# Adding halves of gathered rows on GpSimd, between the gathers of a recommender kernel

### What does this kernel compute?

```python
# e: (2048, 32, 64), the looked-up rows; kernels: (496, 64, 64)
II, JJ = np.triu_indices(32, k=1)
z = jnp.sum(e, axis=-1)
outer = jnp.einsum('bpd,pde,bpe->bp', e[:, II, :], kernels, e[:, JJ, :])
h = jnp.concatenate([z, outer, dense_ctx], axis=1)      # (2048, 544)
h = jnp.maximum(h @ W_top1 + b_top1, 0.0)
h = jnp.maximum(h @ W_top2 + b_top2, 0.0)
y = h @ W_top3
```

### What was edited?

Each landed gather is added half to half by GpSimd, 64 numbers to 32, in a new ring x_fold, four gathers behind the one that is issued. VectorE sums the 32 that are left, once a stage, at groups given by a new table SUM_AT, about one stage later than before. The gathers' wait for products is gone; a gather's ring place is now free when transposed and added, and an x_fold place when VectorE has summed it. In the first quarter stages 6, 7 and 8 are transposed one group later. The transposes of the sums come at group 20. The output row y_sb now lies in h2_sb, with the waits that this needs.

```diff
 for _a in range(STAGES):
-    _g = 0 if _a < 3 else min(FIRST[_a] // GROUP - (_a > 5), (4 * _a - 7) // 3)
+    _g = min(FIRST[_a] // GROUP - (_a > 8), (4 * _a - 7) // 3) if _a > 2 else 0
     BEFORE.setdefault((0, _g), []).append(("x", 0, _a))
...
-    AFTER.setdefault((_q, 18), []).append(("s", _q, 0))
-AFTER.setdefault((0, NG - 1), []).append(("s", 0, 0))
+    AFTER.setdefault((_q, 20), []).append(("s", _q, 0))
+AFTER.setdefault((0, 20), []).insert(0, ("s", 0, 0))
+SUM_AT = {}
+for _q in range(NQ):
+    for _a in range(STAGES):
+        _g = NG * _q + 19 if _a == STAGES - 1 else min(FIRST[_a + 1] // GROUP, 17) if _q == 0 else group_of_stage(_q, _a + 1) + 1
+        SUM_AT.setdefault(divmod(_g, NG), []).append((_q, _a))
...
-            for G in range(NQ * STAGES):
+            def fold_x(k):
+                G, n = divmod(k, GATHERS)
                 q, a = divmod(G, STAGES)
-                if G >= GR:
+                t, f = divmod(n, 2)
+                pool.wait_ge(gather_landed[k % IN_FLIGHT], (k // IN_FLIGHT + 1) * 16)
+                if n == 0 and G >= GR:
+                    pool.wait_ge(x_summed, G - GR + 1)
+                nc.gpsimd.tensor_tensor(x_fold[:, G % GR, t, f, :], gathered[:, G % GR, t, f, 0:D // 2],
+                                        gathered[:, G % GR, t, f, D // 2:D], ALU.add).then_inc(x_folded, 1)
+
+            for k in range(NQ * STAGES * GATHERS):
+                G, n = divmod(k, GATHERS)
+                q, a = divmod(G, STAGES)
+                t, f = divmod(n, 2)
+                if k >= IN_FLIGHT:
+                    fold_x(k - IN_FLIGHT)
+                if n == 0 and G >= GR:
                     pool.wait_ge(tr_filled, place("x", *divmod(G - GR, STAGES)))
-                    pool.wait_ge(x_summed, G - GR + 1)
-                for n in range(GATHERS):
-                    t, f = divmod(n, 2)
-                    if q:
-
-                        pool.wait_ge(prod_ready, GROUP * (group_of_stage(q, a) - 3) + n)
-                    k = G * GATHERS + n
-                    if k >= IN_FLIGHT:
-
-                        pool.wait_ge(gather_landed[k % IN_FLIGHT], k // IN_FLIGHT * 16)
-                    col = ((q * STAGES + a) * 2 + f) * TILES + t
-                    nc.gpsimd.indirect_dma_start(
...
+                    pool.wait_ge(x_folded, (G - GR + 1) * GATHERS)
+                col = ((q * STAGES + a) * 2 + f) * TILES + t
+                nc.gpsimd.indirect_dma_start(
...
+            def sum_x(q, a):
+                G = q * STAGES + a
+                dve.wait_ge(x_folded, (G + 1) * GATHERS)
...
+                nc.vector.tensor_reduce(z_nat[:, q % 2, :, 2 * a:2 * a + 2], x_fold[:, G % GR, :, :, :],
+                                        axis=AX.X, op=ALU.add).then_inc(x_summed, 1)
...
             for q in range(NQ):
                 for g in range(NG):
-                    for what, h, n in BEFORE.get((q, g), ()):
-                        if what == "x":
-                            sum_x(h, n)
+                    for h, a in SUM_AT.get((q, g), ()):
+                        sum_x(h, a)
                     for d in range(GROUP * g, GROUP * (g + 1)):
                         product(q, d)
```

More of the change, by code:

```diff
@@ L62, in group_of_stage @@
 def group_of_stage(q, a):
-    return 18 + 32 * (q - 1) + 2 * a
+    return NG * (q - 1) + 18 + 2 * a
 for _a in range(STAGES):
-    _g = 0 if _a < 3 else min(FIRST[_a] // GROUP - (_a > 5), (4 * _a - 7) // 3)
+    _g = min(FIRST[_a] // GROUP - (_a > 8), (4 * _a - 7) // 3) if _a > 2 else 0
     BEFORE.setdefault((0, _g), []).append(("x", 0, _a))
@@ L102, in dlrm_tower @@
         gathered = sb("gathered", [P, GR, TILES, 2, D])
+        x_fold = sb("x_fold", [P, GR, TILES, 2, D // 2])
         prod = sb("prod", [P, PR, 2, QB])
@@ L109, in dlrm_tower @@
         h2_sb = sb("h2_sb", [P, H2 // P, QB])
-        y_sb = sb("y_sb", [1, QB])
+        y_sb = h2_sb[0:1, 0, :]
         idx = sb("idx", [P, NQ * F * TILES], i32)
@@ L135, in dlrm_tower @@
         reduced = sem("reduced")
+        x_folded = sem("x_folded")
         x_summed = sem("x_summed")
@@ L160, in _ @@
             pool.wait_ge(idx_loaded, 16)
-            for G in range(NQ * STAGES):
+            def fold_x(k):
+                G, n = divmod(k, GATHERS)
                 q, a = divmod(G, STAGES)
-                if G >= GR:
-                    pool.wait_ge(tr_filled, place("x", *divmod(G - GR, STAGES)))
-                    pool.wait_ge(x_summed, G - GR + 1)
-                for n in range(GATHERS):
-                    t, f = divmod(n, 2)
-                    if q:
-                        pool.wait_ge(prod_ready, GROUP * (group_of_stage(q, a) - 3) + n)
-                    k = G * GATHERS + n
-                    if k >= IN_FLIGHT:
-                        pool.wait_ge(gather_landed[k % IN_FLIGHT], k // IN_FLIGHT * 16)
-                    col = ((q * STAGES + a) * 2 + f) * TILES + t
-                    nc.gpsimd.indirect_dma_start(
-                        out=gathered[:, G % GR, t, f, :], out_offset=None, in_=tables[2 * (STAGES - 1 - a) + f],
-                        in_offset=bass.IndirectOffsetOnAxis(ap=idx[:, col:col + 1], axis=0),
-                    ).then_inc(gather_landed[k % IN_FLIGHT], 16)
+                t, f = divmod(n, 2)
[4 more added lines that the diff above has]
+                                        gathered[:, G % GR, t, f, D // 2:D], ALU.add).then_inc(x_folded, 1)
@@ new lines, in _ @@
+            for k in range(NQ * STAGES * GATHERS):
[5 more added lines that the diff above has]
+                if n == 0 and G >= GR:
+                    pool.wait_ge(tr_filled, place("x", *divmod(G - GR, STAGES)))
+                    pool.wait_ge(x_folded, (G - GR + 1) * GATHERS)
+                col = ((q * STAGES + a) * 2 + f) * TILES + t
+                nc.gpsimd.indirect_dma_start(
+                    out=gathered[:, G % GR, t, f, :], out_offset=None, in_=tables[2 * (STAGES - 1 - a) + f],
+                    in_offset=bass.IndirectOffsetOnAxis(ap=idx[:, col:col + 1], axis=0),
+                ).then_inc(gather_landed[k % IN_FLIGHT], 16)
@@ L181, in _ @@
+            for k in range(NQ * STAGES * GATHERS - IN_FLIGHT, NQ * STAGES * GATHERS):
+                fold_x(k)
         @block.sync
@@ L199, in _ @@
                     sp.wait_ge(tr_kept, place("y", q - 1, 0))
-                    sp.dma_start(out[:, (q - 1) * QB:q * QB], y_sb[:]).then_inc(y_stored, 16)
+                    sp.dma_start(out[:, (q - 1) * QB:q * QB], y_sb).then_inc(y_stored, 16)
             sp.wait_ge(y_ready, 1)
-            sp.dma_start(out[:, LAST * QB:NQ * QB], y_sb[:]).then_inc(y_stored, 16)
+            sp.dma_start(out[:, LAST * QB:NQ * QB], y_sb).then_inc(y_stored, 16)
             sp.wait_ge(y_stored, 16 * NQ)
@@ L220, in keep_h2 @@
                 act.wait_ge(tr_filled, place("h2", q, n))
+                if q and n == 0:
+                    act.wait_ge(y_stored, 16 * q)
                 nc.scalar.activation(h2_sb[:, n, :], tr[:], ACT.Relu, bias=b2_sb[:, n:n + 1]).then_inc(tr_kept, 1)
@@ L224, in keep_y @@
                 act.wait_ge(tr_filled, place("y", q, 0))
-                if q:
-                    act.wait_ge(y_stored, 16 * q)
-                nc.scalar.activation(y_sb[:], tr[0:1, :], ACT.Copy).then_inc(tr_kept, 1)
+                nc.scalar.activation(y_sb, tr[0:1, :], ACT.Copy).then_inc(tr_kept, 1)
             def keep_sums(q):
@@ L265, in _ @@
                                      bias=b1_sb[:, n:n + 1]).then_inc(h1_ready, 1)
+            act.wait_ge(y_stored, 16 * LAST)
             for n in range(H2 // P):
@@ L270, in _ @@
             act.wait_ge(y_summed, 1)
-            act.wait_ge(y_stored, 16 * LAST)
-            nc.scalar.activation(y_sb[:], tr[0:1, :], ACT.Copy).then_inc(y_ready, 1)
+            nc.scalar.activation(y_sb, tr[0:1, :], ACT.Copy).then_inc(y_ready, 1)
         @block.vector
@@ L279, in _ @@
             nc.vector.memset(sel[D:P, 31:32], 1.0).then_inc(consts_ready, 1)
[L280 to L288, removed]
             def product(q, d):
@@ L300, in product @@
                 nc.vector.tensor_tensor(prod[:, p % PR, :, :], m_ps[:, p % MR, :, :], other, ALU.mult).then_inc(prod_ready, 1)
+            def sum_x(q, a):
+                G = q * STAGES + a
+                dve.wait_ge(x_folded, (G + 1) * GATHERS)
+                if q >= 2 and a == 0:
+                    dve.wait_ge(tr_filled, place("s", q - 2, 0))
+                nc.vector.tensor_reduce(z_nat[:, q % 2, :, 2 * a:2 * a + 2], x_fold[:, G % GR, :, :, :],
+                                        axis=AX.X, op=ALU.add).then_inc(x_summed, 1)
             for q in range(NQ):
                 for g in range(NG):
-                    for what, h, n in BEFORE.get((q, g), ()):
-                        if what == "x":
-                            sum_x(h, n)
+                    for h, a in SUM_AT.get((q, g), ()):
+                        sum_x(h, a)
                     for d in range(GROUP * g, GROUP * (g + 1)):
```

(3 more changed lines are left out.)

### What does the profiler show before the change?

The page is one execution under the profiler, slowest core; times in us unless marked ns, Lnnn a source line. Parts: engine busy times, 40 slices in busy tenths (PEclk is TensorE's granted clock), DMA queues, the critical chain, the costliest instruction groups (busy, mean ns, idle before and its releaser), DMA issues.

```text
span 1028.7 us, 11896 instructions
## 1 busy us (share of the span) xinstructions
PE 890.4 (87%) x4608; PEld 309.7 (30%) x4608; DVE 641.8 (62%) x579; ACT 69.6 (7%) x113; POOL 485.0 (47%) x518
## 2 busy tenths in 40 slices
PE   0223588689999999999999999998999999999998
PEld 0101122223333333333333333333333333333333
DVE  0103257578787565777777575687787556688850
ACT  0000000000000010000000001000000001000001
POOL 5774735526665444555555454465556444500000
PEclk9956779989999999999999999999999999999999
DMA  9310100101111101111111010111111011100000
GB/s 347 104 26 17 26 14 19 21 9 23 21 22 21 19 13 20 18 20 21 22 21 20 17 18 18 19 21 19 20 21 23 15 19 17 19 2 1 1 1 0
DMA packets 19777, 28.20 MB, mean 27 GB/s; under 512 B 8901, under 2 KB 9413, under 8 KB 18825
## 3 DMA queue, kind: packets, MB, share of 16 engines
q0 software_dynamic: 16384, 16.81, 9.0%
q1 hardware_dynamic: 3336, 10.63, 2.8%
HBM read 27.40 MB, written 0.01 MB: 27 GB/s over the span
## 4 chain that ended last, share of the span: by engine, by line
PE 69%; issue 8%; another core or an unknown queue 6%; DVE 6%; POOL 6%; DMA 4%; ACT 0%; DVEq 0%; POOLq 0%
PE m_ps L386 34%; PE acc L398 20%; DVE prod L300 6%; POOL gathered L176 6%; PE tr L341 4%; DMA gathered<-in_tbl,idx 4%; PE tr L328 3%; PE m_ps L387 2%; PE tr L347 2%; PE m_ps L341 1%; PE tr L339 1%; PE m_ps L347 1%; PE tr L353 1%; DVE z_nat L287 1%
## 5 line engine op out<-in xcount | busy, mean ns | idle before, releaser
L300 DVE TENSOR_TENSOR prod<-m_ps,x_t 128x1024 f32<-128x1024 f32 x512 | 604.8, 1220 | 314.4 <-PE m_ps L387 181.2
L176 POOL DMA_INDIRECT gathered<-in_tbl,idx x512 | 484.3, 946 | 414.4 <-DVE prod L300 174.8
L386 PE MATMUL m_ps<-x_t,k_sb 64*128 64x512 f32 x1024 | 504.0, 622 | 82.9 <-issue 39.2
L387 PE MATMUL m_ps<-x_t,k_sb 64*128 64x512 f32 x1024 | 504.8, 623 | 0.0
L386 PEld LDWEIGHTS m_ps<-x_t,k_sb 64*128 64x128 f32 x1024 | 179.0, 190 | 360.4 <-issue 263.3
L398 PE MATMUL acc<-prod,sel 128*32 128x512 f32 x2048 | 248.7, 604 | 0.0
L387 PEld LDWEIGHTS m_ps<-x_t,k_sb 64*128 64x128 f32 x1024 | 178.8, 190 | 0.0
L398 PEld LDWEIGHTS acc<-prod,sel 128*32 128x32 f32 x2048 | 53.9, 110 | 177.2 <-issue 128.4
L328 PE MATMUL tr<-ident,gathered 128*128 128x128 f32 x256 | 44.1, 297 | 50.8 <-DMA gathered<-in_tbl,idx 42.8
L213 ACT ACTIVATE x_t<-tr 128x512 f32<-128x512 f32 x64 | 38.2, 597 | 487.7 <-PE tr L328 320.5
L287 DVE TENSOR_REDUCE z_nat<-gathered 128x8 f32<-128x512 f32 x64 | 43.2, 676 | 38.0 <-DMA gathered<-in_tbl,idx 38.0
(11 more groups left out here) (24 smaller groups left out, 39.6 us busy)
## 6 DMA issues: line engine op xcount, KB each, us to landing
gathered<-in_tbl,idx POOLq DMA_INDIRECT x512
k_sb<-in_kmat SPq DMA_DIRECT2D x7, 1024.0 KB, 11.7
w_sb<-in_w SPq DMA_DIRECT2D x1, 1280.0 KB
k_sb<-in_kmat SPq DMA_DIRECT2D x2, 256.0 KB, 3.6
k_sb<-in_kmat SPq DMA_DIRECT2D x1, 512.0 KB, 6.0
w_sb<-in_w SPq DMA_DIRECT2D x1, 512.0 KB
idx<-in_ids SPq DMA_DIRECT2D x1, 256.0 KB, 2.8
z_sb<-in_dense_t SPq DMA_DIRECT2D x4, 32.0 KB
```

The lines of the kernel that those rows point to most:

```text
L176: nc.gpsimd.indirect_dma_start(out=gathered[:, G % GR, t, f, :], out_offset=None, in_=tables[2 * (STAGES - 1 - a) + f], in_offset=bass.Ind ...
L300: nc.vector.tensor_tensor(prod[:, p % PR, :, :], m_ps[:, p % MR, :, :], other, ALU.mult).then_inc(prod_ready, 1)
L386: nc.tensor.matmul(m_ps[:, p % MR, 0, :], k_sb[0:D, d, :], x_t[0:D, q % 2, a0, :], start=True, stop=True)
L387: nc.tensor.matmul(m_ps[:, p % MR, 1, :], k_sb[D:P, d, :], x_t[D:P, q % 2, a1, :], start=True, stop=True).then_inc(unit_done, 1)
```

### What were the times without the change?

| quantity | value |
|---|---|
| median of three runs (lowest, highest) | 1031.83 us (1030.52, 1032.25) |
| the profiled execution: its own time, its span | 1030.47 us, 1028.7 us |
| TensorE matmul (PE) busy | 890.4 us, 87% |
| VectorE (DVE) busy | 641.8 us, 62% |
| GpSimd (POOL) busy | 485.0 us, 47% |
| ScalarE (ACT) busy | 69.6 us, 7% |

### What was predicted before the run?

TensorE was taken to bound the later quarters, so what counted was the first quarter, ending near 309 us instead of 337, a gain of about 28 us. The forecast was 1004 us, range 982 to 1045.

### What happened to the run time?

The edit cost 3.6% of the run time.

The changed kernel took 1071.29 us (median of 10 runs, 1063.99 to 1078.51) beside 1034.09 us for the kernel before (10 runs, 1027.12 to 1039.32). The ratio is 1.0365, with a 95% interval of 1.0322 to 1.0409: it became slower by 3.7%.

What follows compares the result with a forecast made beforehand.

Steps and rivals of the forecast that it cites:

- a pace of one gather per 1.25 us: First quarter: an unbroken burst at this pace (0.95 and a gap of 0.30) seems to delay ScalarE and VectorE.
- an addition of some 0.3 us behind each gather: GpSimd: each small addition with its gap estimated at 0.3 us, making 1.55 us per gather.
- the slower pace that was priced: Gathers: a pace near 1.8 us does not delay ScalarE and VectorE; 1.55 us per gather was forecast.
- the ring of four stages: Later quarters: product waits (174.8 us of GpSimd's idle time) go, but the ring still holds gathers back; TensorE stays the limit.
- A gain of 28 us: First quarter: it ends near 309 us, where before it ended near 337 us.
- the sum: First quarter's gathers: 40 + 102 x 1.55 + 3, about 201 us for its last stage, needed at group 17.
- The hold of the ring: First quarter: some 5 us for the ring, before the remaining 15 groups at about 6.9 us each.
- The rival that came true: Additions do not loosen the burst's hold, first quarter gains nothing, later products are delayed: 1050 us; chance of slower 0.33.
- the later quarters' share: The rival's part for the later quarters: unpaced gathers delay products there, about 3% of 600 us.
- off the path: Later quarters: VectorE's sums of 676 ns about halve, without setting the kernel's time.

### Why was the prediction wrong?

**The main cause.** The kernel became 3.7% slower (1071.29 against 1034.09 us) because the gathers lost their wait for products while four of them may be in flight. With that one wait put back, and all else of the change left, the kernel took 0.9894 of the time before; with the wait alone taken from the old kernel it took 1.0582. In long runs of gathers with four in flight, in which GpSimd hardly ever has to wait for a landing (4.4 us in all), ScalarE and VectorE learn of TensorE's finished work up to 23.6 us late, and TensorE, which needs their results, stands still: for the whole of 80 to 100 us, and for 38.0 us of the 500 between 350 and 850 us (18.0 in the old kernel). With two gathers in flight in place of four the same changed kernel took 0.9758 of the old one's time, with TensorE idle for 1.8 us of those 500.

**The steps that failed.** The prediction saw the late handovers in the old trace and put them down to a pace of one gather per 1.25 us, and it took an addition of some 0.3 us behind each gather, 1.55 us in all, to loosen them. The addition took 0.26 us, the gap ahead of a gather shrank from 0.30 to 0.16 us, and a gather went out each 1.40 us. So the burst did not come near the slower pace that was priced, and one stage still reached ScalarE 23.6 us late. But pace was also the wrong quantity: with two gathers in flight the changed kernel issued one each 1.47 us, in runs of up to 103, and no stage came more than 1.4 us late.

From that came the second wrong step, that in the later quarters the ring of four stages would hold the gathers back and TensorE would stay the limit. The ring does limit their number, but not their spacing: it releases 8 or 16 at once. The second and third quarters took 480.7 us against 456.7, which is 24.0 us more.

**The first quarter.** A gain of 28 us was forecast; the quarter ended 22.2 us later. Its first half ended 24.2 us sooner, near the forecast, but not by the steps of the sum, so that agreement is luck. The sum had the quarter's last gather landed at 201 us; it was issued only at 214.7 (at 206.02 in the old kernel), and a handover in that half came 23.6 us late. What did bring the 24.2 us was not taken apart. Then came two things. The hold of the ring was priced at 5 us, but TensorE waited 2.4 and 8.4 us for the last two stages: their gathers stand in line behind additions that need a place in the ring of added halves, and VectorE frees these places late, with its sums of stages 10 and 11 at groups 15 and 17 of the quarter's 32. Earlier sums alone brought the changed kernel from 1.0365 to 1.0185 of the time before. And VectorE sums four stages together at group 17, which frees four places at once, and the next quarter's gathers no longer wait for products: 40 gathers went out in one run from 210 to 266 us. The block of products that ends behind it took 87.5 us (208.95 to 296.45), and 51.6 in the old kernel (233.12 to 284.71).

**The rival that came true.** The prediction named it, with a chance of 0.33 for slower: additions that do not loosen the hold, a first quarter without gain, later gathers that delay products by 3% of 600 us, 1050 us in all. The mechanism was right, and the later quarters' share near (18 us against 24.0). In it the first quarter merely gains nothing; the measured one lost 22.2 us.

**What was right.** VectorE's sums went from 676 to 408 ns, somewhat less than halved. That they lie off the path held for their length, not for their place: done late they keep the ring full, as told above. The additions do not cause the loss: with the wait put back and all additions kept, the changed kernel took 0.9894 of the old one's time (0.9849 to 0.9939). Whether they cost a little that other parts of the change make up for was not taken apart.

**A part of the loss is the clock.** While TensorE stood still its granted clock fell, to a mean of 0.54 from 80 to 100 us, and behind that stop the matmuls ran at the lower of its two levels, 1.2 in place of 2.4 GHz, until about 110 us: 1.06 us each in place of 0.59.

```profile
104.51 1.06 PE L397 MATMUL m_ps<-x_t,k_sb 64*128 64x512 f32 x1
...
111.09 0.59 PE L397 MATMUL m_ps<-x_t,k_sb 64*128 64x512 f32 x1
```

The mean clock went from 0.962 to 0.943. How many of the 37.2 us this makes was not measured.

### What carries over to other kernels?

Ask of a wait not only what it protects but what it spaces out: this one guarded no data, and taking it away cost 4.7 points of the old kernel's time in the changed kernel (1.0365 against 0.9894) and 5.8% in the old one. Where a trace shows late handovers, find by an experiment which quantity governs them (pace, length of the run, number in flight) before an edit counts on one. A ring limits how far ahead an engine runs, not how its work is spaced.

### What did the runs show of the hardware?

In these kernels TensorE's finished work is seen late while GpSimd issues indirect gathers one after another with four in flight, hardly ever waiting for a landing. ScalarE's copies of the stages were up to 23.6 us late in the changed kernel, and 34.5 us in the old one without its wait for products. With two in flight they were at most 1.4 us late in the changed kernel, and 5.1 us in the old one without its wait. The other direction was quick where the delay was longest in the changed kernel: at 102.83 us ScalarE copied for 0.60 us, and TensorE started at 103.53, 0.10 us after it.

In the changed kernel's longest delay the semaphore itself stepped late (at 102.81 us, for a transpose shown as ended by 79.22), so there it was not the reader that was slow. Whether the signal is late, or the work itself ends later than shown, the rows can't tell, since the matmul's end is modelled. The Trainium skill says of such a row (Perfetto Trace Analysis, "Tensor Engine Instruction (MATMUL, LD_WEIGHTS)"): the end is an estimate, and the semaphore is pushed only once PSUM has acknowledged the writes. The trace agrees so far that the delay stands in no row of TensorE, only in the idle time of those who wait for it.

What lies beneath stays open. A shared port is no likely candidate. By the Trainium skill (Trainium Architecture — The Big Picture, "What this means for kernel authors") only VectorE and GpSimd contend on the engines' side of SBUF. VectorE's product took 1219 to 1220 ns in every run, those with late signals and those without, and ScalarE was late as well. Nor was it tried whether three gathers in flight, or the small pauses that a wait for landings leaves, make the difference.

An addition of two 128x32 operands cost GpSimd 261 ns and its gaps; a gather of 128 rows 957 ns. Both stood beside VectorE's products without lengthening them.
